# First layer's experts: the exponentials of queries and keys put into one slot of ScalarE, and the order of Gelu's waits turned round

### What does this kernel compute?

```python
xn = _layernorm(x, axis=-1)
x = x + gcn_residual(xn, ...) + linear_attention(xn[None], Wqkv, Wout, gamma)[0]
    # q = softmax(q, axis=-1) * SCALE over each head of 32; k = softmax(k, axis=2)
    # out = layernorm((q @ (k^T v)) @ Wout)
tokens = _layernorm(x, axis=-1)
    # probs = softmax(tokens @ router_w.T); the two best experts, their shares
for e in range(8):
    h = gelu(tokens @ w1[e] + b1[e], approximate=False)
    out = out + combine[:, e:e + 1] * (h @ w2[e] + b2[e])
x = x + out
xn = _layernorm(x, axis=-1)          # of layer 1
k_phi = where(k > 0, k + 1.0, exp(k))   # k = xn @ Wk + bk
kv = einsum(k_phi, v); k_sum = k_phi.sum(axis=1)
```

### What was edited?

The transpositions of y, their copies and the keys move one slot ahead, from 8 to 11 to 7 to 10, on PE and on ScalarE. The query's exponentials go from slot 7 to slot 10, behind the second tile's keys and directly ahead of the keys' exponentials. VectorE's query softmax goes from slots 8 and 9 to 11 and 12. In Gelu the wait for PE's up-product is now the last before the activation, behind the wait for the down-product.

```diff
 @block.vector, run
-                        elif slot == 8 or slot == 9:
-                            query_softmax(slot - 8)
+                        elif slot == 11 or slot == 12:
+                            query_softmax(slot - 11)
 @block.scalar, gelu
                     at = i * 16 + e * 2
+                    if inner or i > 0 or e >= 2:
+
+                        eng.wait_ge(S.dn_done, at - 2)
                     eng.wait_ge(S.up_done, at + c + 1)
-                    if inner or i > 0 or e >= 2:
-
-                        eng.wait_ge(S.dn_done, at - 2)
                     eng.activation(hid[:, e % 2, c, :], ps_up[c][:, :], ACT.Gelu, bias=b1[:, c, e:e + 1])\
 @block.scalar, run
-                        elif slot == 7:
-                            exp_query(0)
-                            exp_query(1)
                     if back:
-                        if slot == 8 or slot == 9:
-                            keep_y(slot - 8)
-                        elif slot == 10 or slot == 11:
-                            keys(slot - 10)
-                        if slot == 11:
-                            exp_key(0)
-                            exp_key(1)
+                        if slot == 7 or slot == 8:
+                            keep_y(slot - 7)
+                        elif slot == 9 or slot == 10:
+                            keys(slot - 9)
+                    if front and slot == 10:
+                        exp_query(0)
+                        exp_query(1)
+                    if back and slot == 10:
+                        exp_key(0)
+                        exp_key(1)
 @block.tensor, run
-                        if slot == 8 or slot == 9:
-                            turn_y(slot - 8)
-                        elif slot == 10 or slot == 11:
-                            keys(slot - 10)
+                        if slot == 7 or slot == 8:
+                            turn_y(slot - 7)
+                        elif slot == 9 or slot == 10:
+                            keys(slot - 9)
```

More of the change, by code:

```diff
@@ L1811, in gelu @@
                     at = i * 16 + e * 2
-                    eng.wait_ge(S.up_done, at + c + 1)
                     if inner or i > 0 or e >= 2:
                         eng.wait_ge(S.dn_done, at - 2)
+                    eng.wait_ge(S.up_done, at + c + 1)
                     eng.activation(hid[:, e % 2, c, :], ps_up[c][:, :], ACT.Gelu, bias=b1[:, c, e:e + 1])\
```

### What does the profiler show before the change?

One profiled execution on the slowest core, in us unless ns is written; L12 is line 12 of the kernel. 1 busy time (PEld: TensorE's weight loads), 2 busy tenths in 40 slices (PEclk: granted clock), 3 DMA queues, 4 the chain that ended last, 5 costly groups with the idle time before them and its releaser, 6 DMA issues. The chain is left out here.

```text
span 8997.2 us, 141689 instructions
## 1 busy us (share of the span) xinstructions
PE 7140.3 (79%) x33929; PEld 5375.3 (60%) x33929; DVE 6329.0 (70%) x21722; ACT 1674.3 (19%) x3225; POOL 5632.4 (63%) x6033
## 2 busy tenths in 40 slices
PE   4853777767677699999999996888888888877769
PEld 3642555555555477777777774556656656655548
DVE  5754777777777677878787875666666666667754
ACT  0000000000000044444444440111111111112211
POOL 3233777777777567777777775777777777730002
PEclk7666888888888899999999996999988998989989
DMA  1015333333333300000000002333333333333327
GB/s 52 31 43 144 107 107 110 107 110 107 109 107 108 114 18 20 20 20 20 20 20 20 20 19 78 107 111 107 106 110 107 107 109 108 107 84 94 94 79 214
DMA packets 464177, 737.32 MB, mean 82 GB/s; under 512 B 145172, under 2 KB 317613, under 8 KB 463193
## 3 DMA queue, kind: packets, MB, share of 16 engines
q0 software_dynamic: 235408, 493.09, 19.6%
q1 hardware_dynamic: 215070, 224.83, 8.8%
q10 hardware_dynamic: 13240, 15.44, 0.6%
HBM read 624.44 MB, written 108.50 MB: 81 GB/s over the span
## 5 line engine op out<-in xcount | busy, mean ns | idle before, releaser
L894 POOL DMA_INDIRECT sum_gathered<-table,sum_idx x3600 | 3494.2, 971 | 1156.6 <-issue 992.2
L959 PE MATMUL sum_agg_res<-sum_gathered,sum_lay 125*125 125x256 f32 x7200 | 2245.1, 451 | 893.5 <-DMA sum_gathered<-table,sum_idx 353.3
L959 PEld LDWEIGHTS sum_agg_res<-sum_gathered,sum_lay 125*125 125x125 f32 x7200 | 1458.5, 217 | 1450.3 <-DVE all_sums L944 887.9
L944 DVE TENSOR_TENSOR all_sums<-all_sums,sum_agg_res 125x256 f32 x3600 | 1511.4, 420 | 992.1 <-PE sum_agg_res L959 832.7
L1467 POOL DMA_INDIRECT sorted_recs<-fin_rec,fin_pos x1700 | 1700.3, 1000 | 602.0 <-issue 479.8
L925 DVE TENSOR_SCALAR sum_lay<-all_lane,sum_dloc_now,sum_w_now 125x125 f32<-125x125 f32 x3612 | 1291.5, 358 | 21.0 <-DVE sum_xn_tiles L1076 17.5
L1941 PE MATMUL fin_ps_up<-fin_tokens_T,fin_w 128*128 128x250 f32 x3200 | 818.4, 381 | 51.4 <-ACT fin_hidden L1816 51.4
L1949 PE MATMUL fin_ps_dn<-fin_w,fin_hidden 128*125 128x256 f32 x3200 | 817.4, 386 | 10.3 <-DVE fin_acc L1549 9.6
L1941 PEld LDWEIGHTS fin_ps_up<-fin_tokens_T,fin_w 128*128 128x128 f32 x3200 | 572.3, 191 | 160.2 <-ACT fin_hidden L1816 102.6
L1949 PEld LDWEIGHTS fin_ps_dn<-fin_w,fin_hidden 128*125 128x125 f32 x3200 | 568.2, 187 | 136.2 <-issue 61.7
L1816 ACT ACTIVATE fin_hidden<-fin_ps_up,fin_b 128x250 f32<-128x250 f32 x800 | 371.1, 470 | 735.5 <-PE fin_ps_up L1941 733.7
(11 more groups left out here) (526 smaller groups left out, 10696.6 us busy)
## 6 DMA issues: line engine op xcount, KB each, us to landing
sum_gathered<-table,sum_idx POOLq DMA_INDIRECT x3600
sorted_recs<-fin_rec,fin_pos POOLq DMA_INDIRECT x1700
slice_weights<-slices_sw SPq DMA_DIRECT2D x50, 480.0 KB
out_sw<-slice_weights SPq DMA_DIRECT2D x50, 480.0 KB
deg_x_tiles<-in_x SPq DMA_DIRECT2D x100, 125.0 KB
sum_x_tiles<-in_x SPq DMA_DIRECT2D x100, 125.0 KB
fin_x<-in_x SPq DMA_DIRECT2D x100, 125.0 KB
x<-fin_acc SPq DMA_DIRECT2D x100, 125.0 KB
```

The source lines that it names most:

```text
L894: eng.indirect_dma_start(out=self.rows[:, s % self.RING, :], out_offset=None, in_=self.table, in_offset=bass.IndirectOffsetOnAxis(ap=self. ...
L944: eng.tensor_tensor(sums, sums, res, ALU.add).then_inc(self.added, 1)
L959: eng.matmul(self.res[s % self.RES][:, 0, :], self.lay[:, g % 2, l, :], self.rows[0:P, s % self.RING, :], start=True, stop=True).then_inc( ...
```

### How fast was the old version?

| what | before |
|---|---|
| time, median of 3 | 8994.37 us |
| profiled execution: time, span | 8998.77 us, 8997.2 us |
| the expert loop, about | 3150 to 5430 us of the span |
| one turn of the loop (40 turns in 1800 us) | 45.0 us |
| PE, VectorE, ScalarE, GpSimd busy in the 300 us from 3900 | 288.98, 238.56, 145.20, 226.95 us |
| granted clock there | 1.00 |
| PE waiting for Gelu's result, 3300 to 5100 | 42.9 us, 40 times |
| PE waiting for the tokens of VectorE, same stretch | 22.1 us, 40 times |
| PE waiting for the sums of VectorE, same stretch | 7.7 us, 36 times |
| second keys product ends on PE; its two Relus done, load for Exp starts | 4003.83 us; 4004.54 us |
| gcn scale done on VectorE (slot 10) in the turn shown | 4049.24 us |

### What did the forecast say?

The prediction took PE to bound the expert loop, busy 288.98 of 300 us. Added query waits of 96 us less 51 us of Gelu wait gave +45 us: forecast 9040 us, range 8985 to 9080.

### Faster or slower?

Run time went up by 0.83%.

| what | before | after |
|---|---|---|
| time, median | 8990.93 us (8 runs, 8983.74 to 9005.82) | 9066.58 us (8 runs, 9061.78 to 9074.74) |
| ratio, 95% interval | | 1.0083, 1.0072 to 1.0094 |
| span of the profiled execution | 8997.2 us | 9063.0 us |
| first to last down-product of the experts | 3181.7 to 5414.5: 2232.8 us | 3186.5 to 5483.6: 2297.1 us |
| last scatter of GpSimd starts | 5421.0 us | 5486.8 us |

The change makes the kernel slower by 0.8%. Of the 65.8 us between the two spans, 64.3 us lie in the expert loop; what lies ahead of it and behind it keeps its length within 5 us. The interval of the ratio stands for 65 to 85 us, and the traced pair lies at its lower end.

A forecast was written before the change was run, and what follows sets the result against it.

The forecast's parts named there:

- The loss: At the query's two transpositions in the expert loop, PE waits for late softmaxes: 2.0 us a turn, 96 us in all.
- The gain: At Gelu after the router's exponential, the table load moves into ScalarE's idle time: PE's 1.07 us wait goes, about 51 us.
- the query's subtraction: PE reaches the keys about a microsecond sooner and may wait for this subtraction, eating an unsized part of the 51 us.
- A step that failed: In the expert loop PE sets the pace, busy 288.98 of 300 us, so only its waits can be gained or added.
- The saved loads: On ScalarE in the expert loop, the saved pair of table loads was hidden and gives nothing.

### Why was the prediction right in its direction, and where its terms were off?

The main cause: the query's exponentials now wait on ScalarE for the second keys' product, its Relus and a table load, and the softmax reaches PE too late for both transpositions. PE loses 2.16 us in each of some 49 turns. Taking these exponentials out of the keys' slot again, and VectorE's softmax ahead with them, with all the rest of the change kept, removed both waits, took 98 us from PE's loop and brought the ratio from 1.0083 to 1.0015.

- *The loss.* The prediction counted 3.5 us of chain (Relus, load, exponential, softmax) against 2.7 us of PE's chunks, and then 2.2 us of VectorE's work against 1.1 us: waits of 0.9 and 1.1 us, 2.0 us a turn, 96 us. (3.5 less 2.7 is 0.8; that the 0.9 written down lies nearer to the trace is luck.) The two waits are 0.95 and 0.83 us in the trace; counted from start to start of PE's products the turn lost 2.16 us, and with the new slots alone, the waits left as they were, the loop grew by 108.4 us. Moving the keys' additions behind the second softmax cut the second wait to 0.16 us, which shows that part of the chain as well.
- *The gain.* It took it that ScalarE's table load for Gelu runs ahead of only the last of the two waits, and counted PE's 1.07 us a turn, 51 us, as gone. The mechanism held: with the two waits turned round and nothing else changed, PE's wait for Gelu vanished and its loop shrank by 61.5 us. The size was off twice. The boundary of the turn shrank by 1.35 us, not 1.07. And with both halves of the change PE came too soon for VectorE in every second turn: where the loop's body ends (it holds two turns) VectorE starts the next norm 2.85 us late, idle with nothing that the profile shows it waiting for, and PE waits for the query's subtraction, 0.56 us in all. Neither half alone shows this wait. The prediction named it but gave it no term. By these prices the two errors nearly cancel (66 - 13 = 53 us, against 51), which is luck. In the company of the new slots the order of the waits is worth 44 us between the two traces.
- *A step that failed.* It began with PE alone setting the pace. With the waits turned round alone, PE ended its loop 64 us sooner (5350.2 for 5414.5) and the kernel gained only 26 us, 0.3%, because GpSimd's 1700 scatters run on: the last starts at 5415.1, against 5421.0 before the change, and the next stage starts only 12.8 us sooner. Before the change GpSimd was about 7 us ahead of PE at the end of the stage (it stood idle there for 14.83 us behind its last scatter, and for 7.98 us in the run with the waits turned round alone, where it ends the stage itself). In the changed kernel PE is late enough that this doesn't show (GpSimd stands idle for 16.97 us there), so the sum came out near; as a price of the gain by itself, 51 us was too much.
- *The saved loads.* It put the saved pair of table loads at nothing. Before the change PE waited for Gelu once a turn, at the router's load (42.9 us, 40 times in 40 turns), so the other loads were hidden.
- *What it lacked.* Four dips of PE's clock, 1.64 us each, behind the new waits: 6.6 us.

These, with 0.09 us a turn that nothing here accounts for, make the difference of the loop: +45 us forecast, +64.3 us traced. The measured ratio, 1.0083 (1.0072 to 1.0094), is 65 to 85 us, in the upper part of the forecast range (-9 to +86 us).

### What carries over to other kernels?

Two table loads fewer are worth nothing where the loads were hidden; before two uses of a table are put together, count the chain from the later one's input to the consumer of the earlier one, on every engine in between, against the work that the consumer has left. Where a wait stands in front of an instruction that may need a table load, put the wait that ends last directly ahead of it. And before a gain on the busiest engine is added up, see how far ahead of it the next engine ends the stage: here GpSimd was only about 7 us ahead of PE, and 61.5 us of PE's loop gained the kernel 26 us.

### What did the runs show of the hardware that was not expected?

- The place of the table load follows the order of the waits in the program. With the product's wait last, the load started at 4007.49, directly behind the exponential that ended at 4007.48, and only Gelu waited 1.08 us for PE; with it first, the load itself waited 2.46 us. The other wait still holds the load: with the down-product's wait first, 23 loads of the changed kernel's loop waited for a down-product, 6.8 us in all. The Trainium skill, "ScalarE: Activation LUTs", section "What ACT_TABLE_LOAD costs", puts a load at about 1283 ns and a drain of about 1380 ns beside it. This trace agrees on the load (1.28 us) and shows no such drain: the load of 4026.99 follows the Relu of 4026.59 to 4026.97 at once, and the exponential begins 1.29 us after the load (4026.99 to 4028.28). The measurement decides here, 1.3 us a switch.
- Waits of 0.95 and 0.84 us with one up-product of four matmuls between them were followed by the clock's lower level in four of some 48 turns, and not in the others with waits of the same length; with only the slots changed and much the same waits it was two turns. What sets these turns apart is open.
- A scatter of GpSimd comes every 1.26 us at the end of the loop (0.96 us busy and 0.30 us of issue), with PE, VectorE and ScalarE at rest or not. That, 34 to a turn, is 42.8 us; PE's turn in the kernel with the waits turned round alone is about 43.8 us (4003.77 to 4047.92 and on to 4091.38). GpSimd's longer scatters, up to 3.16 us, come on top: from first to last its scatters take 2249.6 us there, 45.0 us a turn.
